# Identity and small constants behind GpSimd's constants, third quarter's statistics ahead of the first shift

## The chip, the cores and the metric

One Trainium2 chip, all 8 cores, each with one sequence of 512 tokens of width 256. The metric is the device time in microseconds of the slowest core, as a median over runs. The cores share nothing but the chip's memory; no data goes between them.

## The reference, cut to what matters

```python
x = x + layernorm(mamba2(layernorm(x)))      # attention-like layer, one sequence per core
x = x + layernorm(moe(layernorm(x)))         # 16 experts, top 4, and a shared expert

def mamba2(u):
    zxbcdt = u @ W_in                        # 256 -> 1156 columns
    z, xBC, dt = split(zxbcdt)
    dt = softplus(dt + dt_bias)
    xBC = silu(causal_dwconv(xBC, conv_w, conv_b))
    A = -exp(A_log)
    ...                                      # scan over chunks, gate by silu(z), norm, @ W_out
```

The change touches only how the first layernorm's statistics are ordered, when two small inputs are fetched, and when `-exp(A_log)` is computed.

## The kernel before, in words

The kernel is written engine by engine: each of the five engines has its own program, in an order written out by hand, and semaphores join them. Tokens lie in four quarters of 128 (`q` = 0 to 3), two quarters make a half (`PAIR` = 2, `i` = 0, 1). Products of float32 precision are made of three fp32r products, so each operand is split in a rounded part (`_hi`) and the rest (`_lo`).

SyncE issues x in two halves (L288), W_in in four parts (L290), and behind them the causal mask, W_out, the router's weights and an index. The parts of W_in come in the order B, C and dt (264 columns over both row halves), the first and the second half of x's channels (512 each), and z (1024, `Z_PART`). ScalarE's queue has the small constants (L438) and the 128x128 identity (L439) as its first two instructions, then a table load (L440), then the exponential and the sign change of `A_log` into `aneg` (L442, L444), for which it waits for the small constants.

GpSimd sets constants in SBUF (L335 to L343) and signals `constants_set`. TensorE waits for that and runs 14 warm-up products (L1063), then waits for the identity and transposes the normed x (`turn_input`, L1058).

The x thread: VectorE takes BATCH_NORM_STATS2 of each quarter, aggregates and adds epsilon (`in_stats`, L648 to L659); GpSimd raises it to the power -1/2 (L354); VectorE makes the shift (`in_shift`, L661). ScalarE norms quarters 0 and 1 (`norm_x`, L451), rounds the first part of W_in (`high_win`, L446), rounds the transposed first half from PSUM (`high_x`, L455), norms quarter 3, rounds the second part of W_in, the second half of x, and the third part of W_in (L459 to L467). VectorE norms quarter 2 itself (L673) and makes the low parts `xt_lo` (L665). Then it rounds the last part of W_in (L679) and begins with the convolution's older taps (L699).

The W_in thread: GpSimd waits for the second half's shift (L355) and subtracts to get `win_lo` of the four parts, in order, each behind its rounding (`split_win`, L346); after the first it copies the dt columns (L360, L361). TensorE's projections begin with B, C and dt (L1091, L1096), each step behind the piece that it needs, and go on with x's heads (L1049 to L1051).

`aneg` is used by VectorE at L721, the small constants by ScalarE at L472 and VectorE at L699 and L708, the identity by TensorE in all its transposes (first at L1058).

Of the kernel before, what the change touches and what calls it, by code (L numbers as in the profile page):

```python
# [18 lines left out]
PAIR = QS // 2  # L19
# [45 lines left out]
def w_cols(c):  # L65

    return slice(0, U_OFF) if c == SHARED_CHUNKS - 1 else slice(0, W_COLS)
# [25 lines left out]
def sandwich_kernel(nc, x, w_in, w_out, small_d, gates_w, moe_w, ident_d, causal_d, later_d, index_d, out):  # L93
    F32, F32R, U32 = mybir.dt.float32, mybir.dt.float32r, mybir.dt.uint32
    ALU, ACT, AX = mybir.AluOpType, mybir.ActivationFunctionType, mybir.AxisListType
# [4 lines left out]
    def sem(name):  # L100
        if name not in sems:
            sems[name] = whole.enter_context(nc.semaphore(name))
        return sems[name]

    def hold(engine):

        engine.sem_inc(sem("held"), 1)

    def f32(ap):
        return ap.bitcast(F32)  # L110

    def alloc(name, shape, dt=F32):
        return whole.enter_context(nc.sbuf_tensor(name, shape, dt))
# [8 lines left out]
    def tokens(q):  # L122
        return slice(q * P, (q + 1) * P)
# [4 lines left out]
    def half_of(i):  # L128
        return slice(i * HALF, (i + 1) * HALF)

    def steps_of(i):
        return slice(i * PAIR, (i + 1) * PAIR)
# [5 lines left out]
    with whole:  # L138
# [3 lines left out]
        ident = alloc("ident", [P, P])  # L142
# [12 lines left out]
        norm_col, dtb_row, alog_row, d_row = (  # L155
            small[:, after + i * HEADS:after + (i + 1) * HEADS] for i in range(4))
        aneg = alloc("aneg", [P, HEADS])
# [10 lines left out]
        x_in = alloc("x_in", [P, QS, D_MODEL])  # L168
# [7 lines left out]
        st0 = alloc("st0", [P, QS, 6]); mv0 = alloc("mv0", [P, QS, 2])  # L176
# [91 lines left out]
        def expert_rows(r):  # L268

            first = r * P // I_MOE  # L270
            cut = min((first + 1) * I_MOE - r * P, P)
            parts = [(slice(0, cut), first)]
            return parts + ([(slice(cut, P), first + 1)] if cut < P else [])
# [7 lines left out]
        with nc.Block() as block:  # L281
            @block.sync
            def _(sp):
                w_in_v = w_in.rearrange("(k p) n -> p k n", p=P)
                x_v = x.rearrange("(q p) d -> p q d", p=P)

                for i in range(2):
                    sp.dma_start(x_in[:, steps_of(i), :], x_v[:, steps_of(i), :]).then_inc(sem(f"x_loaded{i}"), 16)  # L288
                for i, cols in enumerate(W_IN_PARTS):
                    sp.dma_start(win_raw[:, :, cols], w_in_v[:, :, cols]).then_inc(sem(f"win_loaded{i}"), 16)  # L290
                sp.dma_start(causal[:], causal_d).then_inc(sem("causal_loaded"), 16)
                sp.dma_start(w_o[:], w_out.rearrange("(h p) n -> p h n", p=P)).then_inc(sem("wo_loaded"), 16)
                sp.dma_start(rw_raw[:], gates_w.rearrange("(k p) e -> p k e", p=P)).then_inc(sem("rw_loaded"), 16)
                sp.dma_start(index[:], index_d).then_inc(sem("index_loaded"), 16)

                def load_raw(c):

                    if c >= RAW_SLOTS:
                        sp.wait_ge(sem("w_lo_done"), c - RAW_SLOTS + 1)
                    sp.dma_start(raw[c % RAW_SLOTS][:, w_cols(c)], moe_w[c, :, w_cols(c)]).then_inc(sem(f"raw_loaded{c % RAW_SLOTS}"), 16)  # L300


                sp.wait_ge(sem("win_lo_done"), len(W_IN_PARTS))
                for c in range(RAW_SLOTS):
                    load_raw(c)

                for c in range(RAW_SLOTS, W_SLOTS + RAW_SLOTS):
                    load_raw(c)
                sp.wait_ge(sem("comb_t_done"), 1)
                sp.dma_start(comb_dram, comb_t[:]).then_inc(sem("comb_stored"), 16)  # L310
                sp.wait_ge(sem("comb_stored"), 16)

                def load_spread(r):
                    if r >= SPREAD_SLOTS:

                        sp.wait_ge(sem("weighted_done"), r - SPREAD_SLOTS + 1)
                    for rows, e in expert_rows(r):
                        sp.dma_start(spread[r % SPREAD_SLOTS][rows, :], comb_dram[e:e + 1, :].to_broadcast(  # L318
                            [rows.stop - rows.start, SEQ])).then_inc(sem(f"spread_loaded{r % SPREAD_SLOTS}"), 16)

                for r in range(SPREAD_SLOTS):
                    load_spread(r)
                for r in range(ROUTED_CHUNKS):
                    if r >= SPREAD_SLOTS:
                        load_spread(r)
                    if W_SLOTS + RAW_SLOTS + r < CHUNKS:
                        load_raw(W_SLOTS + RAW_SLOTS + r)
                for q in LAST_ORDER:
                    sp.wait_ge(sem("final_done"), LAST_ORDER.index(q) + 1)
                    sp.dma_start(out[tokens(q), :], final[:, q, :]).then_inc(sem("out_stored"), 16)  # L330
                sp.wait_ge(sem("out_stored"), 16 * QS)
# [103 lines left out]

            @block.scalar
            def _(act):
                act.dma_start(small[:], small_d).then_inc(sem("small_loaded"), 16)  # L438
                act.dma_start(ident[:], ident_d).then_inc(sem("ident_loaded"), 16)  # L439
                nc.scalar.preload_act_table_set("natural_log_exp_and_others")  # L440
                act.wait_ge(sem("small_loaded"), 16)
                nc.scalar.activation(aneg[:], alog_row, ACT.Exp).then_inc(sem("a_exp_done"), 1)  # L442
                act.wait_ge(sem("a_exp_done"), 1)
                nc.scalar.activation(aneg[:], aneg[:], ACT.Copy, scale=-1.0).then_inc(sem("dt_step"), 1)  # L444

                def high_win(i):  # L446
                    cols = W_IN_PARTS[i]
                    act.wait_ge(sem(f"win_loaded{i}"), 16)
                    nc.scalar.activation(win_hi[:, :, cols], win_raw[:, :, cols], ACT.Copy).then_inc(sem("win_hi_done"), 1)

                def norm_x(q):  # L451
                    act.wait_ge(sem(f"shift0_done{q // PAIR}"), 1)
                    nc.scalar.activation(x_norm[:, q, :], x_in[:, q, :], ACT.Identity, bias=shift0[:, q:q + 1], scale=rs0[:, q:q + 1]).then_inc(sem(f"x_normed{q}"), 1)

                def high_x(i):  # L455
                    act.wait_ge(sem("xt_filled"), i + 1)
                    nc.scalar.activation(xt_hi[:, :, half_of(i)], p_xt_norm[i][:].rearrange("p (k n) -> p k n", k=KD), ACT.Copy).then_inc(sem("xt_hi_done"), 1)

                norm_x(0)  # L459
                norm_x(1)  # L460
                high_win(0)
                high_x(0)
                norm_x(3)
                high_win(1)
# [180 lines left out]
            @block.vector  # L645
            def _(dve):

                def in_stats(i):  # L648
                    dve.wait_ge(sem(f"x_loaded{i}"), 16)
                    for q in range(i * PAIR, (i + 1) * PAIR):  # L650
                        last = nc.vector.bn_stats(st0[:, q, :], x_in[:, q, :])
                    last.then_inc(sem("st0_done"), 1)
                    dve.wait_ge(sem("st0_done"), i + 1)
                    hold(dve)
                    for q in range(i * PAIR, (i + 1) * PAIR):
                        last = nc.vector.bn_aggr(mv0[:, q, :], st0[:, q, :])
                    last.then_inc(sem("mv0_done"), 1)
                    dve.wait_ge(sem("mv0_done"), i + 1)
                    nc.vector.tensor_scalar(ve0[:, steps_of(i)].unsqueeze(2), mv0[:, steps_of(i), 1:2], LN_EPS, None, ALU.add).then_inc(sem("ve0_done"), 1)  # L659

                def in_shift(i, qs):  # L661
                    dve.wait_ge(sem("rs0_done"), i + 1)
                    nc.vector.scalar_tensor_tensor(shift0[:, qs].unsqueeze(2), mv0[:, qs, 0:1], -1.0, rs0[:, qs].unsqueeze(2), ALU.mult, ALU.mult).then_inc(sem(f"shift0_done{i}"), 1)

                def low_x(i):  # L665
                    dve.wait_ge(sem("xt_hi_done"), i + 1)
                    nc.vector.tensor_tensor(xt_lo[:, :, half_of(i)], p_xt_norm[i][:].rearrange("p (k n) -> p k n", k=KD), f32(xt_hi[:, :, half_of(i)]), ALU.subtract).then_inc(sem("xt_lo_done"), 1)

                in_stats(0)
                in_shift(0, slice(0, PAIR))  # L670
                in_stats(1)
                in_shift(1, slice(QS - 1, QS))
                nc.vector.tensor_scalar(x_norm[:, PAIR, :], x_in[:, PAIR, :], mv0[:, PAIR, 0:1], rs0[:, PAIR:PAIR + 1], ALU.subtract, ALU.mult).then_inc(sem(f"x_normed{PAIR}"), 1)  # L673
# [779 lines left out]
```

## Time and profile before

| | us |
|---|---|
| median of 3 runs (183.15 to 183.2) | 183.16 |
| the profiled execution's own time | 183.24 |
| its span on core 3, the slowest of 8 (178.3 to 181.5) | 181.5 |
| TensorE busy (matmul) on core 3 | 170.1 |
| VectorE, ScalarE, GpSimd busy on core 3 | 107.8, 89.7, 83.1 |
| ScalarE's queue issues the small constants and the identity at | 0.74, 1.19 |
| SyncE issues x's halves at (two issues in 0.96 us) | 0.74 to 1.70 |

All times count from the start of the span. A busy TensorE is not a TensorE at its peak. A timeline row gives start, duration, engine, line, operation, tile written and tiles read, and in brackets how long the engine stood idle before it and what released it. Several equal instructions in a row are merged with a count. "DMA to landing" is the time from the issue on a queue to the last of a transfer's packets.

### The profile page before, as it was taken

The numbers are of one execution on the slowest core, as the hardware profiler recorded it, in microseconds if no ns is written. First come the engines' busy times: TensorE is split into PE (matmuls) and PEld (weight loads), VectorE is DVE, ScalarE is ACT, GpSimd is POOL, SyncE is SP. The second block draws the span as 40 slices with busy tenths as digits, with TensorE's granted clock in tenths as the row PEclk, the third lists the DMA queues.
The fourth block names the chain that finished last, engine by engine and source line by source line (L and its number), as shares of the span: only waits on it lengthen the run. The fifth ranks groups of instructions, "written<-read, shape, count | busy, mean of one in ns | idle before, by whom it ended". The sixth has DMA issues, their size and how long they took to land.

```text
span 181.5 us, 2883 instructions; the slowest of 8 cores (178.3 to 181.5 us)
## 1 busy us (share of the span) xinstructions
PE 170.1 (94%) x1023; PEld 146.0 (80%) x1023; DVE 107.8 (59%) x246; ACT 89.7 (49%) x159; POOL 83.1 (46%) x75
## 2 busy tenths in 40 slices
PE   5899998998999999999879999999999999999980
PEld 4577677886789989988668888888888888888870
DVE  0559997678758469651566775445544445545564
ACT  3385999663743644570345644444444444442231
POOL 2295599846668400182065564444444444440012
PEclk9999999999999999999999999999999999999999
DMA  5880700003412410039948689965545575120003
GB/s 120 176 244 7 254 10 0 2 0 80 116 42 87 106 71 0 5 29 82 337 130 207 163 210 199 147 175 175 181 144 172 158 157 158 60 63 0 0 0 116
DMA packets 11199, 19.87 MB, mean 110 GB/s; under 512 B 1824, under 2 KB 4512, under 8 KB 11184
## 3 DMA queue, kind: packets, MB, share of 16 engines
q1 hardware_dynamic: 10752, 19.53, 42.2%
q10 hardware_dynamic: 432, 0.15, 0.4%
q8 instruction: 8, 0.13, 0.4%
q14 instruction: 7, 0.06, 0.1%
HBM read 19.12 MB, written 0.56 MB: 108 GB/s over the span
## 4 chain that ended last, share of the span: by engine, by line
PE 66%; DMA 11%; DVE 10%; ACT 5%; issue 4%; SPq 2%; POOLq 1%; DVEq 0%; POOL 0%
PE bank L1049 12%; PE bank L1051 12%; PE bank L1050 12%; PE bank L1338 5%; DMA win_raw<-in_W_in 5%; PE bank L1339 5%; PE bank L1340 5%; DMA win_raw<-in_moe 5%; PE bank L1249 4%; PE bank L1189 2%; DVE bank L964 2%; DVE conv L699 1%; SPq L318 1%; PE bank L1204 1%; DVE seg_lo L976 1%
## 5 line engine op out<-in xcount | busy, mean ns | idle before, releaser
L381 POOL TENSOR_TENSOR w_lo<-win_raw,w_hi 128x768 fp32r<-128x768 f32 x15 | 27.7, 1848 | 34.7 <-ACT w_hi L538 34.1
L599 ACT ACTIVATE seg_hi<-bank 128x512 fp32r<-128x512 f32 (+2 forms) x34 | 17.8, 522 | 47.6 <-DVE bank L964 47.6
L381 POOL TENSOR_TENSOR win_lo<-win_raw,win_hi 128x768 fp32r<-128x768 f32 (+1 forms) x13 | 23.5, 1805 | 26.9 <-ACT win_hi L538 26.3
L961 DVE TENSOR_TENSOR weighted<-bank,spread 128x512 f32<-128x512 f32 x22 | 15.2, 692 | 27.3 <-ACT bank L589 23.2
L976 DVE TENSOR_TENSOR seg_lo<-bank,seg_hi 128x512 fp32r<-128x512 f32 (+2 forms) x34 | 20.3, 597 | 18.2 <-ACT seg_hi L599 17.9
L1049 PE MATMUL bank<-xt_hi,win_hi 128*128 128x512 f32 (+1 forms) x76 | 28.1, 370 | 1.0 <-DVE bank L964 1.0
L1051 PE MATMUL bank<-xt_hi,win_lo 128*128 128x512 f32 (+1 forms) x76 | 27.8, 365 | 0.0
L1050 PE MATMUL bank<-xt_lo,win_hi 128*128 128x512 f32 (+1 forms) x76 | 27.6, 363 | 0.0
L1049 PE MATMUL bank<-xt_hi,w_hi 128*128 128x512 f32 (+1 forms) x72 | 26.1, 363 | 1.1 <-DVE bank L964 0.7
L1050 PE MATMUL bank<-xt_lo,w_hi 128*128 128x512 f32 (+1 forms) x72 | 25.7, 357 | 0.0
L1051 PE MATMUL bank<-xt_hi,w_lo 128*128 128x512 f32 (+1 forms) x72 | 25.7, 357 | 0.0
L964 DVE TENSOR_TENSOR bank<-weighted,bank 128x512 f32<-128x512 f32 (+2 forms) x34 | 20.4, 601 | 5.5 <-PE bank L1051 2.7
L589 ACT ACTIVATE bank<-bank 128x512 f32<-128x512 f32 x22 | 12.8, 584 | 11.8 <-PE bank L1051 11.8
L1338 PE MATMUL bank<-w_hi,seg_hi 128*128 128x256 f32 x60 | 17.0, 284 | 0.0
L1049 PEld LDWEIGHTS bank<-xt_hi,win_hi 128*128 128x128 f32 x76 | 14.3, 188 | 3.2 <-POOL win_lo L381 1.2
L1340 PE MATMUL bank<-w_hi,seg_lo 128*128 128x256 f32 x60 | 16.9, 281 | 0.0
L1339 PE MATMUL bank<-w_lo,seg_hi 128*128 128x256 f32 x60 | 16.8, 281 | 0.0
L1051 PEld LDWEIGHTS bank<-xt_hi,win_lo 128*128 128x128 f32 x76 | 14.3, 188 | 2.5
L1049 PEld LDWEIGHTS bank<-xt_hi,w_hi 128*128 128x128 f32 x72 | 13.6, 188 | 3.2 <-issue 1.4
L1050 PEld LDWEIGHTS bank<-xt_lo,win_hi 128*128 128x128 f32 x76 | 14.3, 188 | 1.9
L1051 PEld LDWEIGHTS bank<-xt_hi,w_lo 128*128 128x128 f32 x72 | 13.6, 188 | 2.1
L1338 PE MATMUL bank<-win_hi,seg_hi 128*128 128x256 f32 (+1 forms) x52 | 15.0, 289 | 0.2
(184 smaller groups left out, 342.0 us busy)
## 6 DMA issues: line engine op xcount, KB each, us to landing
win_raw<-in_moe SPq DMA_DIRECT2D x27, 384.0 KB, 3.8
spread<-comb_scratch SPq DMA_DIRECT2D x8, 256.0 KB, 4.5
spread<-comb_scratch SPq DMA_DIRECT2D x4, 224.0 KB, 4.2
spread<-comb_scratch SPq DMA_DIRECT2D x4, 192.0 KB, 4.2
spread<-comb_scratch SPq DMA_DIRECT2D x4, 160.0 KB, 4.8
x_in<-in_x SPq DMA_DIRECT2D x2, 256.0 KB, 4.7
win_raw<-in_W_in SPq DMA_DIRECT2D x2, 256.0 KB, 7.9
win_raw<-in_W_in SPq DMA_DIRECT2D x1, 512.0 KB, 9.7
```

What stands on the lines that cost most here:

```text
L381: nc.gpsimd.tensor_tensor(w_lo[slot_of(c)][:, w_cols(c)], raw[c % RAW_SLOTS][:, w_cols(c)], f32(w_hi[slot_of(c)][:, w_cols(c)]), ALU.subtr ...
L589: nc.scalar.activation(p_g[b][:], p_g[b][:], ACT.Silu).then_inc(sem("silu_g_done"), 1)
L599: nc.scalar.activation(h_hi[s % H_SLOTS][rows, cols], hidden_bank(s)[rows, cols], ACT.Copy).then_inc(sem("h_hi_done"), 1)
L961: nc.vector.tensor_tensor(weighted[b][:], p_g[b][:], spread[r % SPREAD_SLOTS][:], ALU.mult).then_inc(sem("weighted_done"), 1)
L964: nc.vector.tensor_tensor(hidden_bank(s)[rows, cols], weighted[b][rows, cols], hidden_bank(s)[rows, cols], ALU.mult).then_inc(sem("hidden_ ...
L976: nc.vector.tensor_tensor(h_lo[s % H_SLOTS][rows, cols], hidden_bank(s)[rows, cols], f32(h_hi[s % H_SLOTS][rows, cols]), ALU.subtract).the ...
L1049: nc.tensor.matmul(dst, lh, rh, start=start, stop=False)
L1050: nc.tensor.matmul(dst, lh, rl, start=False, stop=False)
L1051: return nc.tensor.matmul(dst, ll, rh, start=False, stop=stop)
L1338: nc.tensor.matmul(dst, hh[:, tokens(q)], hi, start=(s == (0, EARLY)[q // PAIR] and q % PAIR == 0), stop=False, skip_group_check=True)
L1339: nc.tensor.matmul(dst, hh[:, tokens(q)], lo, start=False, stop=False, skip_group_check=True)
L1340: last = nc.tensor.matmul(dst, hl[:, tokens(q)], hi, start=False, stop=(s in (EARLY - 1, FIRST_ROUTED - 1, len(STEPS) - 1)), skip_group_ch ...
```

## The change

The two small transfers leave the head of ScalarE's queue. The table load comes first, then a wait for GpSimd's `constants_set`, then the identity and after it the small constants. The two operations for `aneg` move behind the first rounding of W_in (`high_win(0)`). On VectorE the statistics of a quarter become a step of their own; the third quarter's goes between the first half's aggregation and its shift, the fourth's after the shift.

```diff
             def _(act):
+                nc.scalar.preload_act_table_set("natural_log_exp_and_others")
+                act.wait_ge(sem("constants_set"), 1)
+                act.dma_start(ident[:], ident_d).then_inc(sem("ident_loaded"), 16)
                 act.dma_start(small[:], small_d).then_inc(sem("small_loaded"), 16)
-                act.dma_start(ident[:], ident_d).then_inc(sem("ident_loaded"), 16)
-                nc.scalar.preload_act_table_set("natural_log_exp_and_others")
...
+                norm_x(0)
+                norm_x(1)
+                high_win(0)
                 act.wait_ge(sem("small_loaded"), 16)
                 nc.scalar.activation(aneg[:], alog_row, ACT.Exp).then_inc(sem("a_exp_done"), 1)
                 act.wait_ge(sem("a_exp_done"), 1)
                 nc.scalar.activation(aneg[:], aneg[:], ACT.Copy, scale=-1.0).then_inc(sem("dt_step"), 1)
...
-                norm_x(0)
-                norm_x(1)
-                high_win(0)
                 high_x(0)
...
+                def quarter_stats(q):
+                    dve.wait_ge(sem(f"x_loaded{q // PAIR}"), 16)
+                    nc.vector.bn_stats(st0[:, q, :], x_in[:, q, :]).then_inc(sem("st0_done"), 1)
+
                 def in_stats(i):
-                    dve.wait_ge(sem(f"x_loaded{i}"), 16)
-                    for q in range(i * PAIR, (i + 1) * PAIR):
-                        last = nc.vector.bn_stats(st0[:, q, :], x_in[:, q, :])
-                    last.then_inc(sem("st0_done"), 1)
-                    dve.wait_ge(sem("st0_done"), i + 1)
+                    dve.wait_ge(sem("st0_done"), (i + 1) * PAIR)
...
+                quarter_stats(0)
+                quarter_stats(1)
                 in_stats(0)
+                quarter_stats(2)
                 in_shift(0, slice(0, PAIR))
+                quarter_stats(3)
                 in_stats(1)
```

## Rows read from the trace of the kernel before

**Rows 1.** The cores: us from first to last instruction, mean granted TensorE clock.

```profile
core 1: 180.8 us, clock 1.000
...
core 3: 181.5 us, clock 0.999
core 4: 180.7 us, clock 0.992
```

**Rows 2.** The chain of waits of core 3, shares of the span by engine.

```profile
PE 66%; DMA 11%; DVE 10%; ACT 5%; issue 4%; SPq 2%; POOLq 1%; DVEq 0%; POOL 0%
```

**Rows 3.** The same chain in order of time: start, us, what.

```profile
2.76 0.47 SPq L290
...
3.27 9.66 DMA win_raw<-in_W_in
```

**Rows 4.** Timeline of core 3, TensorE: start, us, what, count, [idle before, releaser].

```profile
1.97 5.75 PE L1063 MATMUL bank<-seg_hi,rows_r 128*128 128x512 f32 x14 [1.97 <-POOL rows_r L342]
...
20.92 0.27 PE L1166 MATMUL bank<-ident,bc_act 64*128 64x64 f32 x1 [0.28 <-ACT bc_act L498]
```

**Rows 5.** Timeline of core 3, VectorE, 5 to 14 us.

```profile
5.12 0.75 DVE L651 BATCH_NORM_STATS2 st<-x_in 128x6 f32<-128x256 f32 x2 [5.12 <-DMA x_in<-in_x]
...
6.30 0.17 DVE L659 TENSOR_SCALAR ve<-mv 128x2 f32<-128x2 f32 x1
7.35 0.16 DVE L663 SCALAR_TENSOR_TENSOR shift<-mv,rs 128x2 f32<-128x2 f32 x1 [0.88 <-POOL rs L354]
...
12.96 1.19 DVE L679 CAST win_hi<-win_raw 128x1024 fp32r<-128x1024 f32 x1 [0.73 <-DMA win_raw<-in_W_in]
```

**Rows 6.** Timeline of core 1, VectorE, the same cast.

```profile
12.33 0.69 DVE L679 CAST win_hi<-win_raw 128x1024 fp32r<-128x1024 f32 x1
```

**Rows 7.** Timeline of core 3, GpSimd, 1 to 14 us.

```profile
1.68 0.24 POOL L342 MEMSET rows_r<- 128x64 f32 x2
...
9.82 0.86 POOL L349 TENSOR_TENSOR win_lo<-win_raw,win_hi 128x264 fp32r<-128x264 f32 x1 [0.27 <-DVE shift L663]
...
11.02 2.59 POOL L349 TENSOR_TENSOR win_lo<-win_raw,win_hi 128x512 fp32r<-128x512 f32 x2
```

**Rows 8.** Timeline of core 3, ScalarE, 3 to 13 us.

```profile
3.91 0.20 ACT L442 ACTIVATE aneg<-small 128x4 f32<-128x4 f32 x1 [0.95 <-DMA small<-in_small]
4.14 0.21 ACT L444 ACTIVATE aneg<-aneg 128x4 f32<-128x4 f32 x1
...
8.55 0.41 ACT L449 ACTIVATE win_hi<-win_raw 128x264 fp32r<-128x264 f32 x1
9.17 0.60 ACT L457 ACTIVATE xt_hi<-bank 128x512 fp32r<-128x512 f32 x1 [0.21 <-PE bank L1058]
9.78 0.60 ACT L453 ACTIVATE x_norm<-x_in,shift,rs 128x256 f32<-128x256 f32 x1
...
10.91 0.60 ACT L457 ACTIVATE xt_hi<-bank 128x512 fp32r<-128x512 f32 x1
...
11.59 0.63 ACT L449 ACTIVATE win_hi<-win_raw 128x512 fp32r<-128x512 f32 x1
```

**Rows 9.** Core 3, DMA: x's issues, W_in's third, the identity's, ScalarE's queue 3.0 to 4.2.

```profile
DMA to landing us min/median/max: 4.4/4.7/5.0
...
win_raw<-in_W_in SPq DMA_DIRECT2D x1, 256.0 KB, 8.8
...
ident<-in_ident ACTq DMA_DIRECT2D x1, 64.0 KB, 4.3
...
q10 hardware_dynamic: 158, 0.07, 19.7%
```

**Rows 10.** Timeline of core 0, VectorE, the first statistics.

```profile
3.86 0.75 DVE L651 BATCH_NORM_STATS2 st<-x_in 128x6 f32<-128x256 f32 x2 [3.86 <-DMA x_in<-in_x]
```

**Rows 11.** Core 4: x's two issues, and the first shift in VectorE's timeline.

```profile
DMA to landing us min/median/max: 3.5/4.5/5.4
...
6.54 0.16 DVE L663 SCALAR_TENSOR_TENSOR shift<-mv,rs 128x2 f32<-128x2 f32 x1 [0.88 <-POOL rs L354]
```

More of the change, by code:

```diff
@@ L437, in _ @@
             def _(act):
+                nc.scalar.preload_act_table_set("natural_log_exp_and_others")
+                act.wait_ge(sem("constants_set"), 1)
+                act.dma_start(ident[:], ident_d).then_inc(sem("ident_loaded"), 16)
                 act.dma_start(small[:], small_d).then_inc(sem("small_loaded"), 16)
-                act.dma_start(ident[:], ident_d).then_inc(sem("ident_loaded"), 16)
-                nc.scalar.preload_act_table_set("natural_log_exp_and_others")
[L441 to L444, printed above, removed]
                 def high_win(i):
@@ L461, in _ @@
                 high_win(0)
+                act.wait_ge(sem("small_loaded"), 16)
+                nc.scalar.activation(aneg[:], alog_row, ACT.Exp).then_inc(sem("a_exp_done"), 1)
+                act.wait_ge(sem("a_exp_done"), 1)
+                nc.scalar.activation(aneg[:], aneg[:], ACT.Copy, scale=-1.0).then_inc(sem("dt_step"), 1)
                 high_x(0)
```

## The prediction

> **What bounds the kernel now.** I read the cores first [rows 1]: the time is that of the slowest, core 3 with 181.5 us; cores 1 and 4 come next with 180.8 and 180.7. The change touches only the first 12 us, so the question is what sets core 3's first 12 us. The chain of waits for the whole span [rows 2] is TensorE's for two thirds, and the same chain in order of time [rows 3] shows where TensorE does not rule: a transfer of W_in that ends at 12.93 and then VectorE's rounding of its last part. The next thing to see is that TensorE comes back on the chain at 20.92 and has then waited 0.28 us for ScalarE [rows 4]. So the first layers of the kernel hang by two threads: the x thread (x, statistics, norm, transpose, projections), which has 0.28 us to spare, and the W_in thread (last parts of W_in, their rounding, the convolution), which has none.
>
> What does the W_in thread wait for? VectorE's cast starts at 12.96 and takes 1.19 us [rows 5]; on core 1 the same cast takes 0.69 [rows 6]. On core 3 GpSimd is in two `win_lo` subtractions from 11.02 for 2.59 us, to 13.61 [rows 7], and the cast ends at 14.15, 0.54 after that. On core 1 it starts before GpSimd's second one and is done in 0.69. The Trainium skill (SBUF — State Buffer, shared port pair) has a two-port copy of VectorE and a GpSimd instruction exclude each other, the first one in keeping the pair; by that rule, the two rows agree. So the cast's end is GpSimd's end plus 0.54, and the landing at 12.93, which the chain names, has some 0.6 us to spare behind it. GpSimd's second subtraction starts at 11.02 + 1.29 = 12.31, when the first is over; its input, ScalarE's third rounding, ended at 11.59 + 0.63 = 12.22 [rows 8]; and that rounding started at 11.59 because its part of W_in landed at 2.76 + 8.8 = 11.56 [rows 9] (2.76 is when the third of SyncE's four issues for W_in began [rows 3]). The W_in thread can thus come forward by 12.31 - 12.22 - some 0.05 for the handover = 0.04 us, and no more, unless that part lands earlier.
>
> **The change part by part.**
>
> (a) The identity (64 KB) and the small constants go behind the table load and behind GpSimd's constants, set at 1.68 + 0.24 = 1.92 [rows 7]. Their issues move from 1.19 and 0.74 to about 2.0 and 2.5. Nothing else is moved past on SyncE's or GpSimd's queue, and ScalarE has nothing to do before x's norm. In exchange x has the engines alone. The price is not in the trace. Bounds: at least 0; at most, from rows, the gap between the landings of x's first half on core 3 and on core 0, where VectorE starts on it at 5.12 and 3.86 [rows 5, 10], so 1.3. I take 0.24: ScalarE's queue has 19.7% of the engines' time in the 1.2 us from 3.0 to 4.2 [rows 9], when x's packets are under way. That is near the lower end, as the identity's packets are the only ones that x certainly meets. Then x, its statistics and shift, and ScalarE's norm come 0.24 earlier. The identity is first needed by the transposes, after the 14 warm-up products that fill TensorE from 1.97 to 7.72 [rows 4]. It took 4.3 us to land [rows 9]; from 2.0 that is 6.3, and it costs nothing unless it takes over 5.7.
>
> (b) The two tiny operations on A_log (exponential and sign) leave an idle ScalarE at 3.91 and come in behind the first rounding of W_in, which ends at 8.55 + 0.41 = 8.96. They take 4.14 + 0.21 - 3.91 = 0.44 us. ScalarE was idle for 0.21 there, waiting for the transposes, before `xt_hi` at 9.17 [rows 8]. So they cost 0.23. From 9.17 ScalarE works without a gap through the fourth quarter's norm (9.78), the second rounding, the second `xt_hi` (10.91) [rows 8], and all of it moves by 0.23. Cover gone, that is the whole 0.44; the lower end is 0, where the transposes are late anyway.
>
> (c) VectorE takes the third quarter's statistics into the 0.88 us in which it waits for GpSimd's power [rows 5], in place of after the shift. One BATCH_NORM_STATS2 is about half of 0.75, 0.37 us. It fits if x's second half is there: issued at 1.2, it took the longer 5.0 and landed at 6.2 [rows 9], and VectorE is free at 6.30 + 0.17 = 6.47. The second shift comes 0.37 earlier. Who uses it? ScalarE's fourth-quarter norm stands behind `xt_hi` in its own order and started at once at 9.78, so nobody there. GpSimd's first subtraction, which waited for the shift until 9.82 [rows 7], is 0.37 earlier, but its next, at 11.02, needs ScalarE's second rounding, which ended at 10.91, where `xt_hi` followed it, and only follows (a) and (b). So (c) is worth between 0 and 0.06; I count 0.
>
> **Sum on core 3.** x thread: -0.24 + 0.23 = -0.01 us, and it has 0.28 to spare. W_in thread: the same -0.01 on ScalarE, and the cap of -0.04 behind it; the bytes in front of the third part of W_in are the same as before, only in another order. So -0.01 to -0.04; call it -0.03. With no gain from (a) it is +0.22, the whole of (b) on GpSimd's second subtraction less what stood between. On core 4 x's second half lands at 1.2 + 5.4 = 6.6 while the shift stood at 6.54 [rows 11]: (c) now holds that shift until 6.6 + 0.41, minus 0.24, so +0.2, and with (b) about +0.45: 181.15, still below core 3. The profiled execution took 183.24, 1.7 over its span; the median of the runs shown is 183.16, 0.08 less. The forecast is 183.16 - 0.03, that is 183.1, and its own range 183.1 to 183.4. A change of under 0.2% (0.37 us) is about what a measurement of this kernel can't tell from none, so this is "the same".
>
> **The rivals.**
>
> 1. Faster: the W_in parts come forward with x. The same requests bring the first half of x at 5.1 on core 3 and at 3.9 on core 0 [rows 5, 10], so half a microsecond and more hangs on how the packets of eight cores meet, and a start with x alone may shift it all. If the third part lands 0.4 to 0.8 earlier, core 3 gives that back until core 4 (with its +0.2 to +0.45) is the slowest: -0.4 to -0.6, so 182.55 to 182.75. Against it: no byte is saved.
>
> 2. Faster: the order of cast and subtraction turns round, as on core 1. If the last part lands while GpSimd is between its two subtractions, the cast ends up to 0.5 earlier and the 0.28 of TensorE's slack bounds the gain: -0.3, so 182.85; it needs the landing 0.6 earlier than 12.93, or GpSimd as much later, and so is rare by itself. The rule for it is that of the skill's page named above.
>
> 3. Slower: the third quarter's statistics hold the first shift. They end 0.41 after x's second half lands, the shift stood 2.25 after the first (7.35 - 5.1), so it is late when the landings are over 1.84 apart. On core 3 they are 1.1 apart, on core 4 2.3 [rows 9, 11]. With core 4's gap on core 3: +0.46 + 0.23 - 0.24 = +0.45 on both threads, 183.6; it decides from a gap of about 2.2. The Trainium skill (DMA: Bandwidth & Descriptors, queues and arbitration) has each DMA engine take turns between the queues it has work for. By it the identity, issued at 2.0, cuts into x's second half in place of the first, and the gap grows by 0.24. On core 3 that makes 1.3, still short of 1.84; no row here shows it.
>
> 4. The change does not do what it says: the identity's transfer was never in x's way (x's latency is its own). Then +0.22, 183.4, inside the first case's range.
>
> **How the numbers follow.** Forecast with rival 4: 0.45. Rivals 1 and 2: 0.31 together. Rival 3, with a late identity or an unlucky meeting of packets on W_in: 0.24. Hence faster by over 0.2% 0.31, within 0.2% 0.45, slower 0.24. The range reaches down through rival 1 to 182.5 and up to rival 3's price and a little, 183.7.
>
> **What would show it.** In the changed profile the first statistics of core 3 should start at about 4.9 instead of 5.12; `xt_hi` at about 9.2, directly behind the two A_log operations, with no idle time for the transposes; the second pair of statistics apart, one before the shift; the third part of W_in landing near 11.6, GpSimd's second subtraction ending near 13.6, TensorE's transposes of bc_act at about 20.9. Wrong would be: x landing over 0.5 earlier on all cores (then a), a W_in landing that moved by more than 0.2 (rival 1 or its reverse), a shift that waits for x's second half on the slowest core (rival 3), or TensorE waiting for the identity at 7.72.

## The result, and the profile after

The changed kernel is slower: 183.87 us as a median of 20 runs against 183.18 for the kernel before in the same series, a ratio of 1.0040 with a 95% interval of 1.0024 to 1.0056. A second series on another chip gave 183.48 against 182.98, ratio 1.0029 (1.0017 to 1.0040). The forecast was 183.1, range 182.5 to 183.7, "the same" with 0.45 and "slower" with 0.24: the time lies above the range, and the change moved it up by 0.7 us where the sum had it down by 0.03. The profiled execution below took 183.51.

The lines of the changed kernel carry its own numbers: the norm of x is L449 there, the rounding of W_in L445, `xt_hi` L453, `aneg` L459 and L461, the transposes L1062. In the experiments' kernels some of them stand a few lines off. First the cores of the profiled execution, to be read against [rows 1]. The slowest is now core 1, and core 3, which the prediction followed, is among the fastest.

```profile
core 1: 181.7 us, clock 0.991
core 2: 181.5 us, clock 0.999
core 3: 179.0 us, clock 1.000
core 4: 181.4 us, clock 0.999
```

VectorE's timeline of core 1 after the change. It answers to [rows 5]: x's first half is there at 3.56, where core 1 had it at 5.20 before; the third quarter's statistics follow at 4.81, ahead of the shift, and cost the shift nothing.

```profile
3.56 0.75 DVE L650 BATCH_NORM_STATS2 st<-x_in 128x6 f32<-128x256 f32 x2 [3.56 <-DMA x_in<-in_x]
...
4.81 0.42 DVE L650 BATCH_NORM_STATS2 st<-x_in 128x6 f32<-128x256 f32 x1
5.79 0.16 DVE L663 SCALAR_TENSOR_TENSOR shift<-mv,rs 128x2 f32<-128x2 f32 x1 [0.56 <-POOL rs L354]
```

ScalarE's timeline of core 1, then that of core 4, answering to [rows 8]. The norm starts at 5.99, but then come two waits that core 1 did not have before: 0.83 for W_in's first part and 0.48 for the small constants. On core 4 the second is 1.08, and `xt_hi` starts at 9.78, where it started at 8.36 before.

```profile
5.99 1.09 ACT L449 ACTIVATE x_norm<-x_in,shift,rs 128x256 f32<-128x256 f32 x2 [3.97 <-DVE shift L663]
7.91 0.42 ACT L445 ACTIVATE win_hi<-win_raw 128x264 fp32r<-128x264 f32 x1 [0.83 <-DMA win_raw<-in_W_in]
8.82 0.21 ACT L459 ACTIVATE aneg<-small 128x4 f32<-128x4 f32 x1 [0.48 <-DMA small<-in_small]
...
9.17 0.58 ACT L453 ACTIVATE xt_hi<-bank 128x512 fp32r<-128x512 f32 x1
```

```profile
7.92 0.42 ACT L445 ACTIVATE win_hi<-win_raw 128x264 fp32r<-128x264 f32 x1 [0.64 <-DMA win_raw<-in_W_in]
9.43 0.21 ACT L459 ACTIVATE aneg<-small 128x4 f32<-128x4 f32 x1 [1.08 <-DMA small<-in_small]
...
9.78 0.58 ACT L453 ACTIVATE xt_hi<-bank 128x512 fp32r<-128x512 f32 x1
```

The DMA issues of core 4 after the change, with size and time to landing, answering to [rows 9]. The identity takes 5.7 us in place of 3.6, the small constants, issued at 2.35, 7.1 in place of 3.1.

```profile
ident<-in_ident ACTq DMA_DIRECT2D x1, 64.0 KB, 5.7
small<-in_small ACTq DMA_DIRECT2D x1, 20.5 KB, 7.1
```

Why so long is seen in core 4's DMA queues, one microsecond at a time: packets, MB, share of the 16 engines. Before, from 2 to 3 us, ScalarE's queue (q10) gets 120 packets through while x is only starting.

```profile
q1 hardware_dynamic: 107, 0.11, 33.9%
q10 hardware_dynamic: 120, 0.02, 17.2%
```

After, from 2 to 3 us it has none, from 4 to 5 us 39 and from 7 to 8 us still 76, beside 112 and 207 of SyncE's queue.

```profile
q1 hardware_dynamic: 209, 0.21, 78.7%
...
q1 hardware_dynamic: 112, 0.06, 51.1%
q10 hardware_dynamic: 39, 0.02, 7.7%
...
q1 hardware_dynamic: 207, 0.20, 67.7%
q10 hardware_dynamic: 76, 0.01, 7.2%
```

The Trainium skill (DMA: Bandwidth & Descriptors, latency and other measured facts) has the latency of memory rise tenfold under load, to 2 us. The trace goes the same way: from issue to landing the same 20.5 KB took 7.1 - 3.1 = 4.0 us longer. That is a whole transfer and not one access, and the place behind the identity has a part in it; the experiment that swaps the two separates the parts.

All cores, before and after, from the timelines: when x's first half is there, when the small constants land (issue plus time to landing, good to 0.1), ScalarE's wait for them, when `xt_hi` starts, and when TensorE's transposes of bc_act (L1166 before, L1170 after) start, the point at 20.92 in [rows 4] where both threads have met.

| core | x there | small constants land | wait after | `xt_hi` starts | bc_act transposes |
|---|---|---|---|---|---|
| 0 | 3.86, 4.28 | 2.9, 8.6 | 0.45 | 8.10, 8.92 | 19.70, 20.45 |
| 1 | 5.20, 3.56 | 4.2, 8.8 | 0.48 | 9.25, 9.17 | 20.65, 20.70 |
| 2 | 4.03, 4.00 | 3.2, 8.9 | 0.90 | 8.07, 9.20 | 20.14, 20.73 |
| 3 | 5.12, 3.64 | 3.8, 8.4 | under 0.1 | 9.17, 8.78 | 20.92, 20.31 |
| 4 | 4.31, 3.77 | 3.8, 9.5 | 1.08 | 8.36, 9.78 | 20.10, 21.04 |
| 5 | 3.97, 3.99 | 3.2, 8.6 | 0.75 | 8.51, 8.94 | 20.08, 20.22 |
| 6 | 4.56, 3.85 | 3.7, 9.5 | 0.55 | 8.61, 9.84 | 20.31, 21.10 |
| 7 | 4.35, 3.68 | 3.1, 8.2 | none | 8.41, 8.77 | 20.12, 20.38 |
| median | 4.33, 3.81 | | | 8.46, 9.05 | 20.13, 20.57 |

x is 0.5 us earlier at the median, and the latest core has it 0.9 earlier. Nine microseconds into the span that is lost, and 0.6 more. TensorE's granted clock is 1.00 on every core from 0 to 12 and from 12 to 21 us, before and after, so no fall of the clock is the loss.

One pair of executions overstates what x won. The four profiled kernels with both transfers at the head (before, and three of the runs below) have x at 3.95 to 4.33 us as medians and at 4.46 to 5.20 on their latest cores; the seven with both behind the constants have 3.64 to 3.93 and 3.92 to 4.50. From the middle of the one to the middle of the other it is 0.3 us at the median and 0.8 on the latest core.

### The profile page after: what moved, and what is told of

It is laid out like the page before. It is cut to its first block, busy times and chain, and to the rows that moved or that the text cites. A ratio compares the mean times of both kernels' runs of the same rounds, so it can differ in the third digit from the quotient of the medians.

```text
span 181.7 us, 2883 instructions; the slowest of 8 cores (179.0 to 181.7 us)
## 1 busy us (share of the span) xinstructions
PE 169.9 (93%) x1023; PEld 146.3 (81%) x1023; DVE 108.1 (59%) x246; ACT 89.3 (49%) x159; POOL 82.9 (46%) x75
## 4 chain that ended last, share of the span: by engine, by line
PE 66%; DMA 11%; DVE 10%; ACT 5%; issue 4%; SPq 2%; POOLq 1%; DVEq 0%; POOL 0%
PE bank L1053 12%; PE bank L1055 12%; PE bank L1054 12%; PE bank L1342 5%; PE bank L1343 5%; PE bank L1344 5%; DMA win_raw<-in_moe 5%; DMA win_raw<-in_W_in 5%; PE bank L1253 4%; PE bank L1193 2%; DVE bank L968 2%; DVE conv L703 1%; SPq L318 1%; PE bank L1208 1%; DVE seg_lo L980 1%
```

## The experiments

Every ratio is to the kernel before on the same chip. In the table "latest" is the core whose bc_act transposes start last in the profiled execution. An interval of 0.0025 to either side is 0.46 us, as much as the loss itself: such a ratio can show that the loss is gone, but it can't tell 0 from 0.2 us.

| run | ratio (95% interval) | `xt_hi`, median | bc_act, median and latest |
|---|---|---|---|
| before (first series) | 1 | 8.46 | 20.13, 20.92 |
| the change (first series) | 1.0040 (1.0024 to 1.0056) | 9.05 | 20.57, 21.10 |
| the change again | 1.0029 (1.0017 to 1.0040) | 8.78 | 20.15, 20.87 |
| ScalarE's half only | 1.0022 (0.9996 to 1.0048) | 8.74 | 20.26, 21.32 |
| VectorE's half only | 0.9998 (0.9976 to 1.0020) | 8.65 | 20.18, 20.53 |
| A_log's place only | 0.9999 (0.9973 to 1.0025) | 8.39 | 19.95, 20.23 |
| change, A_log later | 0.9993 (0.9970 to 1.0016) | 8.47 | 20.03, 20.28 |
| change, small constants at the head | 0.9995 (0.9980 to 1.0010) | 8.57 | 20.16, 20.74 |
| change, small constants ahead of the identity | 1.0050 (1.0023 to 1.0078) | 9.14 | 20.56, 21.21 |
| change, a third transfer ahead | 1.0122 (1.0085 to 1.0159) | 10.29 | 21.68, 24.07 |
| A_log later, 12 warm-up products | 1.0010 (0.9984 to 1.0037) | 8.19 | 19.88, 20.32 |
| identity at the head, A_log later, 12 | 0.9998 (0.9981 to 1.0015) | 8.51 | 20.02, 20.26 |
| identity on SyncE's queue, A_log later, 12 | 1.0003 (0.9974 to 1.0033) | 7.91 | 19.72, 20.61 |
| before, 12 warm-up products | 1.0002 (0.9979 to 1.0025) | 8.20 | 19.88, 20.45 |

**The change again**, the yardstick.

> The whole change once more, as the yardstick of this series. Theory (small constants land late and hold ScalarE ahead of xt_hi): slower than before by 0.3 to 0.8 us; ScalarE idle 0.3 to 1.1 us ahead of the exponential of A_log on most cores, released by the landing of the small constants. Rival (x's transfer or W_in moved): the same total, but it would go with W_in's third and fourth part landing later than before on the slow cores.

183.48 against 182.98. The idle time ahead of the exponential is there again, 0.41 to 1.06 us on seven cores. The parts of W_in do not land later than before: the third at 10.1 as a median of the cores where it was 10.3 before, the fourth at 11.9 against 12.2. The first part, for which core 1 waited 0.83 us in the profile above, landed at 7.2 before, at 7.9 there and at 7.1 here, with the loss present both times. The rival has nothing to stand on.

**The A_log operations later.** The change, with the wait for the small constants where ScalarE is idle anyway.

```diff
-                (after high_win(0))
-                act.wait_ge(sem("small_loaded"), 16)
-                nc.scalar.activation(aneg[:], alog_row, ACT.Exp)...
+                (after high_win(2), before conv_start(0, BC))
+                act.wait_ge(sem("small_loaded"), 16)
+                nc.scalar.activation(aneg[:], alog_row, ACT.Exp)...
```

> The whole change, with the two A_log operations and their wait moved from behind the first rounding of W_in to ahead of the first conv_start, where ScalarE is idle for 0.7 us anyway. Theory (the wait for the small constants is the whole loss): the loss goes, and what x won by its early landing shows, so between 0.4 us faster than before and the same; xt_hi starts within 0.1 us of the transposes. Rival (the transfers behind x crowd W_in and the identity): still 0.3 us or more slower than before.

0.9993, so the loss is gone: the interval ends at 1.0016, just below where that of the change again begins. ScalarE's timeline of core 4: `xt_hi` at 8.28, the exponential at 11.21 without a wait.

```profile
7.75 0.42 ACT L445 ACTIVATE win_hi<-win_raw 128x264 fp32r<-128x264 f32 x1 [0.23 <-DMA win_raw<-in_W_in]
8.28 0.60 ACT L453 ACTIVATE xt_hi<-bank 128x512 fp32r<-128x512 f32 x1
...
11.21 0.19 ACT L471 ACTIVATE aneg<-small 128x4 f32<-128x4 f32 x1
```

What x won does not show, as `xt_hi` now stands behind the transposes, and those behind the warm-up or the identity (below).

**ScalarE's half only.** The change without its VectorE part.

> Only ScalarE's half of the change (transfers, table load, place of the A_log operations); VectorE as before. Theory: as slow as the whole change, +0.3 to +0.8 us, as the statistics are worth nothing. Rival (the third quarter's statistics hold the first shift): back to before within 0.2 us.

1.0022, 183.44 against 182.98. The loss of 0.46 is nearly that of the whole change in the same series (0.50), though its interval alone reaches down to no change.

**The place of the A_log operations only.** Transfers at the head of the queue as before.

```diff
                 high_win(0)
+                act.wait_ge(sem("small_loaded"), 16)
+                nc.scalar.activation(aneg[:], alog_row, ACT.Exp)...
+                act.wait_ge(sem("a_exp_done"), 1)
+                nc.scalar.activation(aneg[:], aneg[:], ACT.Copy, scale=-1.0)...
```

> The transfers at the head as before and VectorE as before; only the two A_log operations stand behind the first rounding of W_in. It measures their own 0.44 us there without any wait. Theory: +0.1 to +0.25 us, xt_hi directly behind them. Rival (the place alone costs it all, no wait needed): +0.5 us or more.

0.9999, with just under 0.5 us to either side: the rival's 0.5 us or more is excluded, but the theory's 0.1 to 0.25 can't be told from nothing. The timelines show both cases. On cores 2 and 6 ScalarE still stood idle ahead of `xt_hi` for up to 0.1 us, so the transposes were the later; on cores 0, 3, 4 and 7 `xt_hi` followed directly behind the A_log operations, and on cores 1 and 5 the two came together.

**VectorE's half only.**

> Only VectorE's half of the change (third quarter's statistics ahead of the first shift); ScalarE's queue and order as before. Theory: within 0.2 us of before, as nobody waits for the second shift and the third quarter's statistics fit in VectorE's 0.88 us wait. Rival (they hold the first shift where x's second half lands late): +0.2 to +0.5 us, with VectorE idle ahead of the third statistics and the first shift later than GpSimd's power on the slowest core.

0.9998. But the hold that rival 3 of the prediction described is there: VectorE waits for x's second half on six of the eight cores, and on five the first shift is later for it. Core 3 waits 1.39 us for x's second half, and its first shift comes at 7.22, where the distance of [rows 5] (7.35 - 5.12 = 2.23) would have put it at 6.37.

```profile
4.14 0.75 DVE L650 BATCH_NORM_STATS2 st<-x_in 128x6 f32<-128x256 f32 x2 [4.14 <-DMA x_in<-in_x]
...
6.88 0.43 DVE L650 BATCH_NORM_STATS2 st<-x_in 128x6 f32<-128x256 f32 x1 [1.39 <-DMA x_in<-in_x]
7.22 0.14 DVE L663 SCALAR_TENSOR_TENSOR shift<-mv,rs 128x2 f32<-128x2 f32 x1
```

It does not move the end measurably. The cores with a late second half had their first half early, and the latest at bc_act (20.53) is core 1, which did not wait. Core 3 is at 20.30 there, though at the end of the kernel it is the slowest of this execution, with 181.0 us against core 1's 180.9.

**The small constants back at the head**, all else as changed.

```diff
+                act.dma_start(small[:], small_d).then_inc(sem("small_loaded"), 16)
                 nc.scalar.preload_act_table_set("natural_log_exp_and_others")
                 act.wait_ge(sem("constants_set"), 1)
                 act.dma_start(ident[:], ident_d).then_inc(sem("ident_loaded"), 16)
-                act.dma_start(small[:], small_d).then_inc(sem("small_loaded"), 16)
```

> The whole change, but the small constants are issued at the head of ScalarE's queue as before; the identity stays behind the constants and the A_log operations stay behind the first rounding. Theory (the late landing of the small constants is the loss): within 0.3 us of before, no idle time of ScalarE ahead of the exponential, xt_hi median near 8.5 us as before in place of 9.05. Rival (the identity's late landing or the crowding of the engines): +0.3 us or more, xt_hi late behind transposes that wait for the identity.

0.9995. Core 0's ScalarE: no wait ahead of the exponential, although it stands where the change put it. The identity is as late here as in the change (on core 5 TensorE waits 0.95 us for it). So neither the place nor the late identity makes the loss of the change, within an interval that ends at 1.0010; the wait does.

```profile
7.71 0.42 ACT L445 ACTIVATE win_hi<-win_raw 128x264 fp32r<-128x264 f32 x1 [0.53 <-DMA win_raw<-in_W_in]
8.04 0.19 ACT L459 ACTIVATE aneg<-small 128x4 f32<-128x4 f32 x1
...
8.51 0.60 ACT L453 ACTIVATE xt_hi<-bank 128x512 fp32r<-128x512 f32 x1
```

**The two transfers swapped.**

```diff
-                act.dma_start(ident[:], ident_d).then_inc(sem("ident_loaded"), 16)
                 act.dma_start(small[:], small_d).then_inc(sem("small_loaded"), 16)
+                act.dma_start(ident[:], ident_d).then_inc(sem("ident_loaded"), 16)
```

> The whole change with the order of its two late transfers swapped: the small constants first, the identity behind them. Theory (both land late since they are issued into a loaded time, and the second one pays for the first as well): the small constants land at 6 to 7.5 us, so ScalarE does not wait for them, or under 0.3 us; the identity lands at 8 us or later and TensorE waits for it at the transposes; +0.1 to +0.6 us over before. Rival (only many small packets are slow in a loaded time, whatever stands in front of them): the small constants land at 8.3 to 9.5 us as in the change, and the time is that of the change.

1.0050, and the wait changes engines. The small constants land 4.3 to 5.9 us after their issue and ScalarE no longer waits for them; the identity takes 5.7 to 6.6 from an issue near 2.4, and on seven cores TensorE waits for it, 0.47 to 1.74 us. Core 4's TensorE, then its ScalarE:

```profile
8.99 0.66 PE L1062 MATMUL bank<-ident,x_norm 128*128 128x128 f32 x4 [1.50 <-DMA ident<-in_ident]
```

```profile
8.14 0.19 ACT L459 ACTIVATE aneg<-small 128x4 f32<-128x4 f32 x1
...
9.68 0.60 ACT L453 ACTIVATE xt_hi<-bank 128x512 fp32r<-128x512 f32 x1 [1.11 <-PE bank L1062]
```

So the one that is issued second is the later of the two, and it makes a wait wherever its consumer stands in a full engine. It also splits the lateness of the small constants. From issue to landing they took 2.75 us at the head, 5.2 here with nothing of their own queue ahead, and 6.3 behind the identity, as medians over the cores: 2.5 us go with the later time of issue, into x and W_in, and 1.1 with the place behind the identity.

**A third transfer ahead**, to lengthen the suspected wait.

```diff
                 act.dma_start(ident[:], ident_d).then_inc(sem("ident_loaded"), 16)
+                act.dma_start(later[:], later_d).then_inc(sem("later_loaded"), 16)
                 act.dma_start(small[:], small_d).then_inc(sem("small_loaded"), 16)
...
                 high_x(1)
-                act.dma_start(later[:], later_d).then_inc(sem("later_loaded"), 16)
                 high_win(2)
```

> The whole change with one more transfer of 64 KB (the strict mask, needed at 22 us) moved from behind the second xt_hi to between the identity and the small constants. It lengthens the suspected wait and nothing else. Theory: the small constants land 0.7 to 1.8 us later than in the change (at 9.3 to 11 us), ScalarE waits as much longer, and the kernel is 0.9 to 2.2 us slower than before. Rival (the wait is hidden, the loss is elsewhere): the time of the change, +0.3 to +0.7 us.

1.0122, that is 0.0122 * 182.8 = 2.2 us, where the change again lost 0.5. The transfer that comes in between (the later constants) stood further down in the same queue and is not moved past anything else. The exponential starts at 9.1 to 11.2. Core 4 waits 3.27 us where it waited 1.08:

```profile
7.48 0.43 ACT L446 ACTIVATE win_hi<-win_raw 128x264 fp32r<-128x264 f32 x1
11.18 0.20 ACT L460 ACTIVATE aneg<-small 128x4 f32<-128x4 f32 x1 [3.27 <-DMA small<-in_small]
...
11.53 0.58 ACT L454 ACTIVATE xt_hi<-bank 128x512 fp32r<-128x512 f32 x1
```

The edit does more than lengthen the wait, against its expectation. On core 7, the slowest with 184.2 us, TensorE stood idle for 3.53 us behind the late `xt_hi`, and the granted clock was then 0.50 (1.2 of 2.4 GHz) from 13 to 16 us; here its row and the stretch of 13 to 14:

```profile
12.03 0.47 PE L1095 MATMUL bank<-xt_hi,win_hi 128*128 128x256 f32 x2 [3.53 <-ACT xt_hi L454]
```

```profile
13.00:14.00 1.00, 1.00 (x6) 0.85 (x6) 0.18 (x1) 0.81 (x2) 1.00 (x1) 0.50 0.12 29
```

Core 4 had a wait of the same length on ScalarE (3.27 against 3.20) and kept 1.00 there; it ends at 182.9. So, as an estimate from these two cores, 184.2 - 182.9 = 1.3 us of this execution is the clock behind the long idle time, and 182.9 - 181.7 = 1.2 us over the changed kernel's slowest core is left for the wait itself.

Wait gone, in two ways: no loss. Wait as in the change: 0.3 to 0.4%. Wait longer: 1.2%, a part of it through the clock. So the wait is the cause.

**What x's early landing could be worth.** Three versions take the wait away and lift the next cap, and one lifts the cap in the kernel before (all with `WARM_UP = 12`).

> The whole change with the A_log operations ahead of the first conv_start, and 12 warm-up products in place of 14. With 14 the warm-up ended at 7.5 to 8.1 us and was what held the transposes. Theory (behind the warm-up stands the identity, landing at 7.1 to 7.6): TensorE now waits for the identity, transposes start at 7.3 to 7.6, gain 0 to 0.3 us over the same kernel with 14. Rival (the warm-up alone was the cap): transposes start at 7.0 or earlier, gain 0.5 us or more. If fewer warm-up products cost clock, the granted clock of the first 12 us falls and it is slower.

1.0010. The earlier transposes gain no time that can be seen, and the granted clock of the first 12 us stays 1.00 on every core. As expected, behind the warm-up stands the identity on some of the cores: core 2's TensorE waits 0.88 us for it, and the transposes start at 7.0 to 7.7, median 7.45 against 7.77 in [rows 4]'s execution.

```profile
7.47 0.66 PE L1062 MATMUL bank<-ident,x_norm 128*128 128x128 f32 x4 [0.88 <-DMA ident<-in_ident]
```

> The identity is issued at the head of ScalarE's queue, only the small constants go behind the table load and GpSimd's constants; the A_log operations ahead of the first conv_start; third quarter's statistics as in the change; 12 warm-up products. Theory: the identity lands by 4.5 to 5.5 us, x keeps part of its earlier landing, transposes start at 6.9 to 7.6 us, behind the warm-up or x; 0.1 to 0.6 us faster than before. Rival (the first 12 us don't reach the end, W_in's parts bound them): within 0.2 us of before though the transposes start earlier.

0.9998, 182.68 us against 182.74: no better than the kernel before. With the identity first in the queue x is there at 4.27 as a median, as late as before. Its interval lies wholly below that of the changed kernel, but none of the versions is shown to be faster than the kernel before.

In the next one the identity goes to SyncE's queue:

```diff
             @block.sync
...
+                sp.dma_start(ident[:], ident_d).then_inc(sem("ident_loaded"), 16)
                 for i, cols in enumerate(W_IN_PARTS):
```

> The identity on SyncE's queue between x and W_in, the small constants on ScalarE's behind the constants, the A_log operations ahead of the first conv_start, third quarter's statistics as in the change, 12 warm-up products. Theory: x keeps its early landing (median 3.8 us), the identity lands by 6.5, transposes start behind the warm-up at 6.9 to 7.4; W_in's parts 0.1 to 0.3 later; 0.2 us slower to 0.5 us faster than before. Rival (the wait for the shared rows of the experts gives back what the first part wins): within 0.2 us of before though bc_act's transposes start 0.3 us or more earlier.

1.0003. Here the first part works as intended: x at 3.72, `xt_hi` at 7.91, the bc_act transposes at 19.72, 0.4 earlier than before at the median. The time is not seen to follow, though an interval of 0.9974 to 1.0033 would hide a gain of 0.4 us. In the profiled execution, at 183.77 one of the longer, the slowest core is core 5, whose transposes start at 19.71, among the early ones; it loses time from 84 to 98 us, where the experts' routed part begins. The stretches of core 5 and of core 3 (start:end, us, busy times, granted clock, DMA):

```profile
84.00:98.00 14.00, 12.15 (x59) 10.08 (x58) 8.28 (x14) 5.57 (x9) 5.48 (x3) 0.88 0.73 218
```

```profile
84.00:98.00 14.00, 14.00 (x80) 11.95 (x80) 9.45 (x17) 7.40 (x12) 6.90 (x4) 1.00 0.67 207
```

> The kernel before with 12 warm-up products in place of 14 and nothing else. Theory (on the slow cores x holds the transposes, not the warm-up): within 0.2 us of before; transposes of the fast cores start 0.3 to 0.8 us earlier, those of the slow ones not. Rival (the warm-up is the cap on the slowest core): 0.3 us or more faster.

1.0002, so the cap alone is worth nothing that can be seen. The transposes of the fast cores come earlier, those of the slow ones (8.16 at the latest) do not.

## Why the prediction was wrong

**The step that failed** is (b), "So they cost 0.23", together with the half sentence on the small constants in (a). The prediction moved a transfer and its consumer at once, priced the consumer's own 0.44 us, and gave a landing time only to the identity. The small constants never got one, though they are issued last, behind the identity, and the first thing that waits for them now stands ahead of `xt_hi`, from where, as (b) itself says, ScalarE works without a gap. Even the identity's 4.3 us of [rows 9], added to the issue near 2.4, would have given 6.7 and no wait. Measured were 5.8 to 7.1 us and a landing at 8.2 to 9.5, a wait of ScalarE of 0.45 to 1.08 us on six of the eight cores, and `xt_hi` 0.6 us later at the median. So the second half of the error is to have carried over a time to landing from the head of the queue, at 0.74 us, to a place behind the identity and beside W_in.

**The 0.23 itself** is neither confirmed nor refuted: with the operations in that place and no wait the ratio is 0.9999, with 0.5 us to either side.

**(a), x earlier by 0.24**: the right way, and about the right size at the median: 0.5 in the first pair of executions, 0.3 over all of them. On the core that has x latest it was 0.8. Its bound of 1.3 was exceeded on cores 1 and 3 of the first pair, which gained 1.6 and 1.5. The cap behind it, the warm-up, was read rightly, but not the identity, which "costs nothing unless it takes over 5.7": it took 5.2 to 5.8, and TensorE, whose warm-up ended earlier on some cores, waited 0.93 us on core 3, 0.38 on core 0 and 0.24 on core 5, one of the prediction's own signs of being wrong:

```profile
7.76 0.65 PE L1062 MATMUL bank<-ident,x_norm 128*128 128x128 f32 x4 [0.93 <-DMA ident<-in_ident]
```

**(c), the statistics at 0**: held, by VectorE's half alone. Rival 3's hold is real there, but it costs no time that can be measured. In the whole change it is all but absent: VectorE waited for x's second half on core 6 for 0.61 us, and its first shift stood 2.31 us after x, against 2.23 without a hold.

**The W_in thread**: the third part landed at a median of 10.4 against 10.3, as said. On core 3, for which the prediction gave 11.6, it landed at 10.5, by far more than the 0.2 that it had named as a sign of being wrong; the 11.6 was that core's landing in one execution. The rule of the lock on the shared port pair (the Trainium skill, SBUF — State Buffer, shared port pair) is seen again on core 6 after the change, where the cast came between GpSimd's two subtractions: it takes 0.69, and the two subtractions together 3.08 in place of the 2.59 of [rows 7].

```profile
12.75 0.69 DVE L683 CAST win_hi<-win_raw 128x1024 fp32r<-128x1024 f32 x1
```

**Following core 3** was the third mistake. Which core gets its x late is not a property of the core: with both transfers at the head, core 3 had x at 5.12, 4.14, 4.07 and 3.74 us in four executions of four kernels. It was slowest before and among the fastest after. There the prediction had x at 4.9, `xt_hi` at 9.2 and the transposes of bc_act at 20.9; they came at 3.64, 8.78 and 20.31. A sum on one core's slack (that the W_in thread can come forward by 0.04 and no more) bounds that core in that execution, not the maximum over eight.

**The rivals.** None had this mechanism. "A late identity" stood in the chance of rival 3 without a price; its neighbour in the queue was the one. The 0.24 for slower was therefore for other reasons than the one that came true.

**What stays open.** The front gained 0.4 us in the version with the identity on SyncE's queue, and no gain in the time could be seen. From 84 to 98 us TensorE is busy for 14.00 us on cores 0 and 2 before (178.3 and 178.7 us of span) and on cores 3 and 7 after (179.0 each), and for 12.32 and 11.90 on the slowest cores, 3 before and 1 after. The gaps go with one wait that the traces show. VectorE waits for the shared rows of the experts (`spread`, read back from memory), before for 4.09 us on core 3 and 2.64 on core 0, after for 4.43 on core 1 and 2.78 on core 3:

```profile
85.62 0.69 DVE L961 TENSOR_TENSOR weighted<-bank,spread 128x512 f32<-128x512 f32 x1 [4.09 <-DMA spread<-comb_scratch]
```

```profile
82.96 0.69 DVE L961 TENSOR_TENSOR weighted<-bank,spread 128x512 f32<-128x512 f32 x1 [2.64 <-DMA spread<-comb_scratch]
```

SyncE issues the first of these transfers at 78.63 and 77.41 on the two cores, so core 3 brings the 1.2 us with it by which it was behind at bc_act (20.92 against 19.70), and loses 1.5 more in this wait. Why the transfer takes longer on some cores was not tried, and whether this wait gives an earlier front back, as the rival of that version has it, is neither shown nor excluded.

## What to carry to other kernels

When a transfer is moved, write down its new landing time and everything that stands behind the first instruction that waits for it, for the last issued transfer above all; moving producer and consumer together is not neutral if the consumer's engine is the one without gaps. A time to landing holds for the load in which it was measured: here the same 20.5 KB took 2.2 to 3.5 us at the head and 5.8 to 7.1 behind. A tiny operation with a wait belongs where its engine is idle anyway.

## What the runs showed of the hardware

- The 20.5 KB in 128 packets took 3.1 us on core 4 when issued at 0.74, together with x, and 7.1 when issued at 2.35 behind a 64 KB transfer and beside W_in. One more 64 KB ahead made it 8.3.
- Taking 84 KB out of x's way brought x's first half about 0.3 us earlier at the median and 0.8 on the latest core, over eleven profiled executions. The share of the engines' time that those packets had taken (19.7% of 1.2 us) gives 0.24, close to the median's gain and well under the latest core's.
- The granted clock can halve after a wait, and not after every one. Core 7 with the third transfer ahead: TensorE idle for 3.53 us, then 0.50 (1.2 of 2.4 GHz) from 13 to 16 us though it was busy all the time, then 1.00 again. Core 4 of the same execution: idle for 3.00 us, and 1.00 after it. Core 5 of the run with the identity on SyncE's queue: idle for 1.84 us up to 91.54, and 0.50 from 93 to 96, which makes its 0.88 over 84 to 98 us. Core 5 of the change again, the slowest there with 181.8 us, has the same 0.88 in that stretch.
